# Where the |w| sums of the FFN weights are read: twenty chunks of w3 moved into the FFN, the rest spread thinner, and sixteen first pieces in flight

### What does this kernel compute?

```python
# attention: shifted keys and values, RMS norm on q and k, then a layer norm
q = _rmsnorm(x @ wq.T + bq, gq); k = _rmsnorm(x @ wk.T + bk, gk); v = x @ wv.T + bv
k_sh = k[:, idx]; v_sh = v[:, idx]                 # 16 sequence shifts
scores = einsum('cblhd,bslhd->blhsc', q_all, k_sh) * scale   # 5 channel rolls of q
attn = softmax(einsum('blhsc,c->blhs', scores, w_mix[0]))
x = _layernorm(x + einsum('blhs,bslhd->blhd', attn, v_sh) @ wo.T + bo)
# FFN with weights in {-1, 0, 1}: the threshold needs the mean of |w| over the whole matrix
def _quantize(w):                                  # w1, w2: 5632 x 2048, w3: 2048 x 5632
    gamma = jnp.mean(jnp.abs(w))
    return jnp.clip(jnp.round(w / (gamma + 1e-8)), -1.0, 1.0)
hidden = sigmoid(x @ _quantize(w1).T) * (x @ _quantize(w2).T)
x = _layernorm(x + hidden @ _quantize(w3).T)
```

### What does the change do?

- The last 20 of the 44 chunks of w3 (80 of the 528 tiles) are left out of the attention part and read in FFN chunks 0 to 3, as 40 tiles of 512 KB into a ring of their own (`gam2`), ten in each chunk; ScalarE sums them behind its hidden copies.
- The other 448 tiles: four in a slot before the scores begin (slot 25), two from there to slot 159, three from slot 160 (the output strips); the last lies in slot 197 instead of 144.
- The thresholds of w1 and w2 are made as before; that of w3 in FFN chunk 4, where all eight half chunks of w3 for chunks 0 to 3 are quantized one after another.
- The first 12 pieces are loaded into the still unused key ring `kv`, so that 16 pieces are issued at the start instead of 4.
- Attention rows coming back (`ao_in`) go to three buffers in `cst` and `pad` instead of the `gam` ring, and no longer wait for all |w| tiles.

```diff
+NSTG = 12
-GT = 528
 GB = 4
+G3 = 24
+GT = 352 + 4 * G3
+GF = 2 * (44 - G3)
+GSTEP = 4
...
-    for _i in range(0 if _busy else 4):
+    for _i in range(0 if _busy else 4 if _v < SC_FROM[0] else 2 if _v < NQ0 else 3):
...
-    if _c >= 1:
+    if _c == GSTEP:
+        FW += [(2, c, h) for c in range(GSTEP) for h in (0, 1)]
+    elif _c > GSTEP:
         FW += [(2, _c - 1, h) for h in (0, 1)]
...
+    def stg_ap(k):
+        return ap(kv, k * 512, [[1, 512]]) if k < NSTG else ap(stg, (k % 4) * 512, [[1, 512]])
...
+            if c == GSTEP:
+                e.wait_ge(ac_g2, GF)
+                e.tensor_reduce(gcol[:, 2:3], gacc[:, 352:GT + GF], AX.X, ALU.add).then_inc(dv_g, 1)
             gate(c, 0)
-            if c >= 1:
+            if c == GSTEP:
+                thresholds(2, 1, 2)
+            if c > GSTEP:
                 quant(FW_N[(2, c - 1, 0)])
             hid_low(c, 0)
-            if c >= 1:
+            if c > GSTEP:
                 quant(FW_N[(2, c - 1, 1)])
+            if c == GSTEP:
+                for i in range(GSTEP):
+                    quant(FW_N[(2, i, 0)])
+                    quant(FW_N[(2, i, 1)])
...
+                if c < GSTEP:
+                    for i in range(GF * (2 * c + hf) // (2 * GSTEP), GF * (2 * c + hf + 1) // (2 * GSTEP)):
+                        e.wait_ge(g2_ld[i % 4], 16 * (i // 4 + 1))
+                        gt = ap(gam2, (i % 4) * 1024, [[1, 1024]])
+                        e.activation(gt, gt, ACT.Abs, accum_out=gacc[:, GT + i:GT + i + 1]).then_inc(ac_g2, 1)
...
             if v == AV_END[1] + 1:
-                e.wait_ge(ac_g, GT)
-                for k in range(GB):
+                for k in range(AB):
                     ao_in(k)
...
-        for k in range(4):
+        for k in range(NSTG + 4):
             piece(k)
```

More of the change, by code:

```diff
@@ L67 @@
 RW = 22
+KVN, KVB = 3, 4
+NSTG = 12
 PARTS = [(0, 1), (2, 3)]
@@ L81, in key_groups @@
         assert tps == list(range(tps[0], tps[0] + n))
-        k = -(-n // 4)
+        k = -(-n // KVB)
         base = 0
@@ L321 @@
 NTR0 = len(TR_N)
-GT = 528
 GB = 4
+G3 = 24
+GT = 352 + 4 * G3
+GF = 2 * (44 - G3)
+GSTEP = 4
 GAM = {}
 _g = 0
-for _v in range(2, NSLOT - 34):
-    _busy = PLAN[_v]["u"] is not None and sum(1 for f in FEED if f[4] == PLAN[_v]["u"]) >= 8
-    for _i in range(0 if _busy else 4):
+for _v in range(2, NSLOT - 20):
+    _u = PLAN[_v]["u"]
+    _busy = _u is not None and sum(1 for f in FEED if f[4] == _u) >= 8
+    for _i in range(0 if _busy else 4 if _v < SC_FROM[0] else 2 if _v < NQ0 else 3):
         if _g < GT:
@@ L335 @@
 S_GAM = max(max(GAM), SM_SLOT[3]) + 1
+assert S_GAM + 2 < NSLOT - 14
 TR_BEFORE = sum(len(_s["tr"]) for _s in PLAN[:S_GAM])
@@ L339 @@
 AO_N = {k: i for i, k in enumerate(AO)}
+AB = 3
 FW = [(w, 0, h) for w in (0, 1) for h in (0, 1)]
@@ L399, in build_nc @@
     o_gacc = o[0]
-    gacc = sb("gacc", GT)
+    gacc = sb("gacc", 528)
     gcol = sb("gcol", 4)
@@ L435, in build_nc @@
     assert o_stg == o_w + RW * 2048
+    gam2 = sb("gam2", 4096, at=o_w + 2048 * 20)
     q3 = [sb("q3_%d" % i, 2048, BF16, at=o_w + 2048 * 20 + 4096 * i) for i in range(4)]
@@ L446, in build_nc @@
     c_ld = sem("c_ld")
+    stg0_ld = [sem("stg0_ld%d" % i) for i in range(NSTG)]
     stg_ld = [sem("stg_ld%d" % i) for i in range(4)]
@@ L459, in build_nc @@
     cst_ld = [sem("cst_ld%d" % i) for i in range(5)]
-    kv_ld = [sem("kv_ld%d" % i) for i in range(3)]
+    kv_ld = [sem("kv_ld%d" % i) for i in range(KVN)]
     dv_s = sem("dv_s")
@@ L467, in build_nc @@
     ao_st = [sem("ao_st%d" % i) for i in range(2)]
-    ao_ld = [sem("ao_ld%d" % i) for i in range(GB)]
+    ao_ld = [sem("ao_ld%d" % i) for i in range(AB)]
+    g2_ld = [sem("g2_ld%d" % i) for i in range(4)]
+    ac_g2 = sem("ac_g2")
     ac_g = sem("ac_g")
@@ L567, in acc_ap, with wait_stg, ao_ap @@
         return ap(acc, ds * 4096 + tb * 512, [[1, 512]])
-    def feeds_of(u):
-        return [k for k in range(NF) if FEED[k][4] == u]
+    def stg_ap(k):
+        return ap(kv, k * 512, [[1, 512]]) if k < NSTG else ap(stg, (k % 4) * 512, [[1, 512]])
+    def wait_stg(e, k):
+        if k < NSTG:
+            e.wait_ge(stg0_ld[k], 16)
+        else:
+            e.wait_ge(stg_ld[k % 4], 16 * ((k - NSTG) // 4 + 1))
+    def ao_ap(k, off, n):
+        return ap(cst, (k % AB) * 512 + off, [[1, n]]) if k % AB < 2 else pad[:, off:off + n]
     FEEDS = {u: [] for u in range(-1, NU)}
@@ L583, in build_nc @@
     KV_CNT = {}
-    kvn = [0, 0, 0]
+    kvn = [0] * KVN
     for kvi in range(8):
@@ L587, in build_nc @@
             r = kvi * NG + gi
-            kvn[r % 3] += 16
-            KV_CNT[r] = kvn[r % 3]
+            kvn[r % KVN] += 16
+            KV_CNT[r] = kvn[r % KVN]
     K_CST = {S: (0 if STRIPS[S][1] % 2 == 0 else 4) for S in range(12) if STRIPS[S][0] == "K"}
@@ L649, in tr_ao @@
                 k = AO_N[(st, tb)]
-                src, off = gam, (k % GB) * 512
-                e.wait_ge(ao_ld[k % GB], 16 * (k // GB + 1))
+                e.wait_ge(ao_ld[k % AB], 16 * (k // AB + 1))
             else:
-                src, off = ab[st % 2], tb * 512
                 if tb == 0:
@@ L659, in tr_ao @@
                 m = e.transpose(bank[6 + n % 2][:, h * 128:(h + 1) * 128],
-                                ap(src, off + h * 128, [[1, 128]]), ident[:])
+                                ao_ap(AO_N[(st, tb)], h * 128, 128) if st < 2
+                                else ap(ab[st % 2], tb * 512 + h * 128, [[1, 128]]), ident[:])
             m.then_inc(pe_tr, 1)
@@ L711, in second @@
                         e.wait_ge(dv_ev, NKQ + 32)
-                        e.wait_ge(dv_tr, NTR0 + 32)
+                        e.wait_ge(dv_g, 4)
                     for i in range(GC):
@@ L733, in _ @@
                     e.wait_ge(dv_tr, TR_BEFORE)
-                e.matmul(bank[6][:, 0:3], ones[:], gcol[:, 0:3], start=True, stop=True).then_inc(pe_g, 1)
+                e.matmul(bank[6][:, 0:2], ones[:], gcol[:, 0:2], start=True, stop=True).then_inc(pe_g, 1)
             if v < NSLOT:
@@ L743, in _ @@
                 first(c, q)
+                if c == GSTEP and q == 1:
+                    e.wait_ge(dv_g, 3)
+                    e.matmul(bank[6][:, 0:1], ones[:], gcol[:, 2:3], start=True, stop=True).then_inc(pe_g, 1)
             if c % GC == 0 and c > 0:
@@ L808, in low @@
             e.wait_ge(ac_hi, k + 1)
-            e.tensor_tensor(piece_dst(k, 1), ap(stg, (k % 4) * 512, [[1, 512]]), piece_dst(k, 0),
+            e.tensor_tensor(piece_dst(k, 1), stg_ap(k), piece_dst(k, 0),
                             ALU.subtract).then_inc(dv_lo, 1)
@@ L818, in kv_wait @@
             r = kvi * NG + gi
-            e.wait_ge(kv_ld[r % 3], KV_CNT[r])
+            e.wait_ge(kv_ld[r % KVN], KV_CNT[r])
         def score(st, i):
@@ L829, in score @@
             e.tensor_tensor(pair[:, 0:512 * n], ap(ab[st % 2], t0 * 512, [[1, 512 * n]]),
-                            ap(kv, (r % 3) * 2048 + b0 * 512, [[1, 512 * n]]), ALU.mult)
+                            ap(kv, (r % KVN) * KVB * 512 + b0 * 512, [[1, 512 * n]]), ALU.mult)
             e.drain(fusable=True)
@@ L860, in attend @@
                 m = e.scalar_tensor_tensor(
-                    dst, ap(kv, (r % 3) * 2048 + bi * 512 + h * 128, [[1, 128]]),
+                    dst, ap(kv, (r % KVN) * KVB * 512 + bi * 512 + h * 128, [[1, 128]]),
                     ap(sc, st * 512 + (t * 4 + h) * 16 + si, [[1, 1]]),
@@ L930, in quant @@
                 e.wait_ge(pe_w, NCH)
-            if w == 2 and c == 0 and h == 0:
-                e.wait_ge(dv_xr, 32)
             e.drain(fusable=True)
@@ L936, in quant, with thresholds @@
             e.scalar_tensor_tensor(dst, src, th[:, w:w + 1], qa[:], ALU.is_gt, ALU.subtract).then_inc(dv_fq, 1)
+        def thresholds(w0, n, step):
+            e.wait_ge(pe_g, step)
+            e.tensor_scalar(gcol[:, w0:w0 + n], bank[6][:, 0:n], 1.0 / (HID * DM), EPS_FFN, ALU.mult, ALU.add)
+            e.drain(fusable=True)
+            e.tensor_scalar(th[:, w0:w0 + n], gcol[:, w0:w0 + n], 0.5, None, ALU.mult)
+            e.tensor_scalar(th[:, 4 + w0:4 + w0 + n], gcol[:, w0:w0 + n], -0.5, None, ALU.mult).then_inc(dv_g, 1)
         def gate(c, hf):
@@ L965, in _ @@
             if v == S_GAM + 1:
[L966 to L970, removed]
+                thresholds(0, 2, 1)
             tb = v - (NSLOT - 8) - 2
@@ L997, in _ @@
                 e.wait_ge(ac_g, GT)
-                e.tensor_reduce(gcol[:, 0:3], ap(gacc, 0, [[176, 3], [1, 176]]), AX.X, ALU.add).then_inc(dv_g, 1)
+                e.tensor_reduce(gcol[:, 0:2], ap(gacc, 0, [[176, 2], [1, 176]]), AX.X, ALU.add).then_inc(dv_g, 1)
             if v < NSLOT:
@@ L1071, in high @@
             f = FEED[k]
-            e.wait_ge(stg_ld[k % 4], 16 * (k // 4 + 1))
+            wait_stg(e, k)
             if f[0] == "W":
@@ L1079, in high @@
                 e.wait_ge(x_sp[f[2]], 16)
```

(52 more changed lines are left out.)

### What does the profiler show before the change?

One profiled execution on the slowest core, in us unless ns is written; L12 is line 12 of the kernel. 1 busy time (PEld: TensorE's weight loads), 2 busy tenths in 40 slices (PEclk: granted clock), 3 DMA queues, 4 the chain that ended last, 5 costly groups with the idle time before them and its releaser, 6 DMA issues.

```text
span 4309.3 us, 54194 instructions; the slowest of 8 cores (4282.0 to 4309.3 us)
## 1 busy us (share of the span) xinstructions
PE 3972.5 (92%) x17922; PEld 1781.2 (41%) x17922; DVE 2647.2 (61%) x4358; ACT 949.1 (22%) x2410; POOL 167.2 (4%) x228
## 2 busy tenths in 40 slices
PE   7999699979698979787999799999999999999997
PEld 2444244424243434233444344444444444444443
DVE  5416788777878776768866654454454554454546
ACT  3432333222323232534531100000000000000000
POOL 0001000010000001011100000000000000000000
PEclk8889899989899989899999799999999999999999
DMA  7879666888688889896764131231221221321312
GB/s 232 261 207 291 215 204 195 276 260 274 187 259 260 280 277 302 275 307 197 245 232 130 40 117 59 69 96 52 88 88 59 88 83 55 98 73 56 107 59 78
DMA packets 272309, 725.21 MB, mean 168 GB/s; under 512 B 30880, under 2 KB 31136, under 8 KB 262560
## 3 DMA queue, kind: packets, MB, share of 16 engines
q1 hardware_dynamic: 192848, 476.35, 36.1%
q0 software_dynamic: 51712, 197.15, 14.0%
q10 hardware_dynamic: 27472, 48.26, 3.0%
HBM read 644.04 MB, written 77.60 MB: 167 GB/s over the span
## 4 chain that ended last, share of the span: by engine, by line
PE 60%; DVE 15%; DMA 14%; issue 4%; DVEq 4%; ACT 2%; SPq 1%; ACTq 1%; POOL 0%; POOLq 0%
PE bank L692 14%; PE bank L694 14%; PE bank L634 6%; PE bank L635 6%; PE bank L636 6%; DVE pair L829 4%; DMA gam<-w 4%; PE bank L715 3%; PE bank L717 3%; PE pair L717 3%; PE pair L715 3%; DMA kv<-k_h 3%; DMA kv<-v_h 3%; DVE sc L832 3%; DVE ab L860 2%
## 5 line engine op out<-in xcount | busy, mean ns | idle before, releaser
L634 PE MATMUL bank<-ws,xs 128*128 128x512 bf16 x3072 | 1204.4, 392 | 247.5 <-DVE ws L809 207.7
L635 PE MATMUL bank<-ws,xs 128*128 128x512 bf16 x3072 | 1204.4, 392 | 0.0
L636 PE MATMUL bank<-ws,xs 128*128 128x512 bf16 x3072 | 1202.3, 391 | 0.0
L692 PE MATMUL bank<-xs,q 128*128 128x512 bf16 x2816 | 1069.6, 380 | 1.7 <-DVE xs L814 1.7
L694 PE MATMUL bank<-xs,q 128*128 128x512 bf16 x2816 | 1069.4, 380 | 0.0
L634 PEld LDWEIGHTS bank<-ws,xs 128*128 128x128 bf16 x3072 | 307.8, 100 | 669.0 <-issue 363.5
L636 PEld LDWEIGHTS bank<-ws,xs 128*128 128x128 bf16 x3072 | 308.6, 100 | 388.6 <-issue 72.0
L635 PEld LDWEIGHTS bank<-ws,xs 128*128 128x128 bf16 x3072 | 307.5, 100 | 370.0 <-issue 62.5
L860 DVE SCALAR_TENSOR_TENSOR ab<-kv,sc,ab 128x128 f32<-128x128 f32 x1440 | 391.9, 343 | 72.6 <-DMA kv<-v_h 72.3
L692 PEld LDWEIGHTS bank<-xs,q 128*128 128x128 bf16 x2816 | 276.1, 98 | 335.2 <-issue 4.4
L694 PEld LDWEIGHTS bank<-xs,q 128*128 128x128 bf16 x2816 | 276.0, 98 | 333.3 <-issue 2.4
(11 more groups left out here) (77 smaller groups left out, 2242.6 us busy)
## 6 DMA issues: line engine op xcount, KB each, us to landing
gam<-w SPq DMA_DIRECT2D x528, 256.0 KB, 6.8
fw<-w SPq DMA_DIRECT2D x264, 512.0 KB, 4.1
kv<-k_h POOLq DMA_DIRECT2D x56, 1024.0 KB, 12.6
xs<-xs_h SPq DMA_DIRECT2D x56, 1024.0 KB, 15.1
kv<-v_h POOLq DMA_DIRECT2D x56, 1024.0 KB, 8.7
kv<-k_h POOLq DMA_DIRECT2D x40, 768.0 KB, 9.4
kv<-v_h POOLq DMA_DIRECT2D x40, 768.0 KB, 7.9
stg<-xT SPq DMA_DIRECT2D x64, 256.0 KB, 6.2
```

What stands on the lines that cost most here:

```text
L634: e.matmul(bk, xs_ap(tb, 0, j), w_ap(ci, 0), start=(i == 0), stop=False)
L635: e.matmul(bk, xs_ap(tb, 0, j), w_ap(ci, 1), start=False, stop=False)
L636: m = e.matmul(bk, xs_ap(tb, 1, j), w_ap(ci, 0), start=False, stop=(i == n - 1))
L692: e.matmul(bk, qw, ap(xs, hf * 16384 + j * 128, [[4096, 4], [1, 128]]), start=(j == 0), stop=False)
```

### What were the times without the change?

| what | value |
|---|---|
| three timed runs | 4298.12, 4811.77, 4773.84 us |
| profiled execution | 4310.88 us |
| span of its slowest core (core 5) | 4309.3 us |
| TensorE busy | 3972.5 us, 92% |
| VectorE busy | 2647.2 us, 61% |
| ScalarE busy | 949.1 us, 22% |
| data moved | 725.21 MB, mean 168 GB/s |
| chain that ended last, by engine | PE 60%, DVE 15%, DMA 14% |
| the same by line, DMA lines | `gam<-w` 4%, `kv<-k_h` 3%, `kv<-v_h` 3% |

### Faster or slower?

Slower: a run takes 2.1% more time than it did.

Undisturbed executions of the changed kernel took 4384.07, 4389.07 and 4390.59 us, those of the kernel before beside them 4297.48 and 4298.12 us. The ratio is 1.021, 95% interval 1.018 to 1.0239: the change made the kernel slower by about 2%.

A forecast was written before the change was run, and what follows sets the result against it. It took TensorE to be held back by transfers between 300 and 1860 us. Sum: 4298 − 150 + 35 + 10 − 10 = 4183, plus 15 us for collisions, 4198 us; range 4110 to 4285 us.

The forecast's parts named there:

- The gain in slots 25 to 159: Stretch 300 to 1860 us: two tiles a slot instead of four gives back 150 us of 224 us idle TensorE.
- The step that failed: Same stretch: low halves (187.6 us of TensorE waiting) come late because ScalarE stands 351.8 us waiting for |w| tiles.
- The price of the output strips: Output strips, within 1860 to 2300 us: about 96 tiles, 25 MB, added there cost about 35 us.
- The first FFN chunks: FFN: w3's 21 MB fit over four chunks; quantizing eight half chunks in chunk 4 makes TensorE wait 10 us.
- The sixteen early pieces: Start of the kernel: sixteen pieces issued early shorten it by about 10 us.
- The clock of 0.84: Start of the kernel: granted clock of 0.84, said to leave room for no more than about 10 us gain.
- The sentence on how the forecast could miss: Keys, values and VectorE's scores set the slots' pace: 50 us back, strips and FFN lose 70, about 4320 us; no separate chance.

### Why was the prediction wrong?

The prediction was 4198 us, faster; the kernel became slower, 4384 to 4391 us. The main cause is that 96 of the |w| tiles were moved into the first output strips, slots of only about 6 us each, where they lengthened 189.5 us to 253.3 us, while thinning them out in the long slots before, two in a slot instead of four, gave nothing that lasts. With only the pace put back to four tiles a slot, and all else of the change kept, the kernel took 4286 to 4291 us, a little under the 4300 us of the kernel before beside it.

**The gain in slots 25 to 159 was sized at 150 us; it was 32 us, and none of it is shown to come from the thinner pace.** The step that failed was to read ScalarE's 351.8 us of waiting for |w| tiles as the reason why TensorE's weights came late. That wait fell to 138.8 us and TensorE's wait for low halves only from 187.6 to 164.6 us. ScalarE had been early: its freed time turned up as waiting for VectorE (238.5 to 352.0 us on one eviction line). The link between the two, VectorE's wait for the high halves before it makes the low ones, was there but small, and fell by 24 us (300 to 1860 us on the slowest core, the kernel before and then the changed one):

```profile
DVE ws L809 <- ACT ws L1080: 117.1, 66, 9.0
```

```profile
DVE ws L834 <- ACT ws L1115: 93.4, 57, 4.8
```

While scores are made, the stage is set mainly by VectorE and its key loads, before and after. The chain that ended last, 330 to 1200 us on core 7 (share by line), in the kernel before and the changed one:

```profile
by line: DVE pair L829 22.2%; DMA kv<-k_h 17.8%; DVE sc L832 12.5%; issue 9.3%; DVEq L828 8.7%; DVE ab L788 7.9%; DVEq L778 3.5%; DMA stg<-wq 2.7%; DVE ws L809 2.7%; ACT ws L1080 2.2%; DVE pad L779 1.8%; DVE ev L768 1.7%; DMA stg<-wk 1.5%; 
```

```profile
by line: DVE pair L854 18.3%; DMA kv<-k_h 10.2%; DVE sc L857 9.5%; DVE ab L813 8.3%; issue 7.9%; DVEq L853 7.9%; PE bank L657 5.7%; PE bank L659 5.7%; PE bank L658 5.7%; DVEq L803 3.5%; DMA stg<-wq 2.6%; DVE ws L834 2.5%; ACT ws L1115 2.0%; 
```

No |w| tile stands among these shares in either kernel, so halving the tiles could only make key loads a little quicker (1 MB landed in 9.1 us instead of 10.7 us there): 130 tiles fewer gave 19 us, 0.15 us a tile.

In the next stage, up to the first value product, the |w| loads did hold the chain, and even there halving them gave little. Core 7, the kernel before (1197 to 1460 us) and the changed one (1193 to 1452 us):

```profile
by line: DMA gam<-w 34.1%; DVE pair L829 15.1%; DVE sc L832 11.2%; DMA kv<-k_h 9.5%; SPq L1334 7.5%; issue 5.8%; DVEq L828 4.9%; DMA stg<-wv 3.3%; ACT gam L1147 1.9%; SPq L1201 1.3%; SPq L1226 1.2%; DVE ws L809 1.0%; DVE rmat L876 0.8%; ACT
```

```profile
by line: DMA kv<-k_h 29.5%; DVE pair L854 24.8%; DVE sc L857 18.6%; DVEq L853 7.8%; issue 5.7%; DMA stg<-wv 3.6%; DVE sc L908 1.1%; DVE mx L919 1.1%; DVE mx L911 1.1%; DVEq L918 1.0%; DVE ab L813 0.9%; DVE rmat L901 0.9%; DVE sc L913 0.8%; 
```

Their 34.1%, about 90 us, left the chain, and the stage took 255.9 us instead of 262.2 us: key loads and VectorE's scores took their place. In the value stage the thin pace works against itself, because it stretches the tiles over slots that could be free of them. With four a slot and w3's 80 tiles in the FFN, the tiles end in slot 122, and the value stage takes 526.0 us with 24 tiles in it; with the thin pace it takes 549.8 us with 82, and before it took 558.0 us with 104. In all, slot 160, the first of the output strips, comes no sooner with the thin pace (1983.6, 1986.5 and 1995.6 us in three kernels that have it) than with four a slot (1988.6 us). What gain there was came from taking w3's 80 tiles out: with four tiles a slot in both cases, slot 160 comes at 2021.1 us with them and at 1988.6 us without, 26 us of it in the value stage (552.3 and 526.0 us).

**The price of the output strips was taken as 35 us; it was 64 us, and 15 us more in the second strips were not in the sum.** The direction was named, but 35 us was too small: the stage moved 43 MB in 189 us before on core 7, and 70 MB in 251 us after, at 280 GB/s with the queues busy at 0.90. At that rate the added 27 MB alone would take 97 us, so about two thirds of them were paid; the forecast had no other ground for its 35 us than the 35 us in which TensorE was idle in a wider stretch. With these tiles' loads cut to 16 of 512 columns the stage took 209.2 us, with their sums cut instead 247.7 us: transfers first, ScalarE's time second (of which that run left out about half).

The loads reach TensorE by two program orders. On core 7 ScalarE stood 48.1 us for |w| tiles in this stage (none before), VectorE waited 58.7 us for high halves instead of 15.2 us, and SyncE, which issues the weights too, stood 118.8 us until ScalarE had freed one of the four |w| buffers:

```profile
SPq L1276 <- ACT gam L1182: 118.8, 94, 10.4
```

So full queues and a ring of only four buffers, whose loads now land after 6.4 us, are both at hand; a deeper ring, or another place for the |w| loads in SyncE's order, was not tried, and how much each of the two costs stays open. TensorE, idle for more of the stage, also had a lower granted clock, 0.87 after 0.95. The Trainium skill says in "DMA: Bandwidth & Descriptors", section "Issuing engines are not separate DMA queues", that transfers started by different engines share the same 16 DMA engines and interleave; the trace agrees, since the value loads, issued by another engine, went from 7.9 to 10.2 us beside the |w| loads.

In the second strips the reason is the order of SyncE, not bandwidth. Of the last 16 |w| tiles six are issued behind the 8 MB that reload the partial sums and behind the residual rows (`ev`), for which SyncE waits. SyncE's issues on core 7 of the changed kernel (start us, us, what):

```profile
2223.30 19.43 SPq L1277 DMA_DIRECT2D gam<-w  x9
2242.99 14.04 SPq L1369 DMA_DIRECT2D acc<-p_h  x4
2257.07 5.29 SPq L1292 DMA_DIRECT2D pad<-bo  x1
2262.41 1.90 SPq L1286 DMA_DIRECT2D ev<-xn  x2
2264.41 0.57 SPq L1239 DMA_DIRECT2D stg<-wo  x1
2275.87 0.33 SPq L1286 DMA_DIRECT2D ev<-xn  x1
2276.28 1.33 SPq L1277 DMA_DIRECT2D gam<-w  x3
```

From 2242.7 us on no |w| tile is issued for 34 us; the last three follow from 2279 us. ScalarE waits for one, and TensorE, which makes the threshold in its program order, waits for the sum; waits in 2254 to 2480 us on that core, of TensorE and then of ScalarE (total us, times, longest):

```profile
PE pair L756 <- DVE gcol L1024: 17.3, 1, 17.3
...
ACT gam L1182 <- DMA gam<-w: 35.5, 4, 32.4
```

With the late loads made small this stage stayed at 224.4 us (226.5 us in the changed kernel, 211.0 us before), with ScalarE's longest wait for one still 29.9 us (TensorE's for the threshold was 11.7 us): the wait is mostly for the turn, not for the bytes. The kernel before has no such wait of TensorE in this stage.

**The first FFN chunks were taken as 10 us; they cost 15 us** (150.3 to 165.5 us; 165.5 to 167.8 us in the other kernels with w3's sum there, and 150.3 us again with it put back). This step held in its mechanism and nearly in its size: TensorE waits on core 7 about 10 us for the threshold of w3 and about 4 us for the quantized chunks. Two figures behind it were too high without changing the sum: the 21 MB were put at 190 GB/s more, while over four chunks of 39 us they are about 135 by estimate (core 7 moved 205 GB/s there, 99 before), and the two operations on a half chunk take 1.28 and 0.75 us, not twice 1.28.

**The sixteen early pieces were taken as 10 us of gain; they gave none.** Scores begin at 325.8 us before and 328.0 us after, and in the first 320 us of core 7 TensorE waits for low halves for 39 us before and 48 us after; why the pieces do not help was not followed up. The clock of 0.84 in the row that this term rested on belongs to single cores, not to the kernel: in the kernel before two of eight cores have it, in the changed kernel two others, and the rest run the start at 0.96 to 0.98. What 0.84 costs such a core, 15 to 25 us by the first score, early pieces do not give back.

**The sum** by the runs, on the median core: 32 us gained before slot 160, then 64, 15, 15 and 8 us lost, 70 us in all (4294.0 to 4364.4 us). The sentence on how the forecast could miss (50 us back, 70 lost) had the right mechanism and both sizes too kind. The slowest core lost 80 us (4309.3 to 4389.0 us): on cores 2 and 3 the granted clock fell to 0.81 from about 4160 us on (1.00 in most of that time on cores 0, 1 and 4), and their rest of the FFN took about 1745 us instead of 1715. In the two other executions (4384.07 and 4389.07 us) these two again have the lowest mean clock (0.946 to 0.948, the rest 0.953 to 0.956). It does not decide the outcome: the slowest of the other six cores took 4374 to 4379 us in the three. No core of the kernel with four tiles a slot and the same FFN shows this (1714 to 1716 us), so it is not the FFN's work alone; what brought it on stays open.

### What carries over to other kernels?

An engine's wait is a cost only if what it makes is waited for in turn: before background loads are thinned out, follow the chain of that very stage and see whether the load stands on it, and then what would take its place: here 34% of a stage's chain was |w| loads, and halving them gave 6 of 262 us. Work that fills gaps has a price by stage: here a tile of 256 KB cost 0.15 us where VectorE sets the pace (130 tiles, 19 us), 0.33 us in the value stage (80 tiles, 26 us) and 0.66 us in the short output slots (96 tiles, 64 us), so here it was better used up early than spread evenly. When a stream's last tiles move to a later stage, read which issues of that queue stand in front of them, and who waits for their sum.

### What did the runs show of the hardware that was not expected?

At a mean of 280 GB/s on core 7, with eight cores running the same stage, the queues were at 0.90 busy and the loads of values and weights took about a third to a half longer (7.9 to 10.2 us and 4.3 to 6.4 us) than at 228 GB/s and 0.72. At 210 GB/s and 0.69, with the late loads made small, they took the same as at 228 (7.8 and 4.4 us). The Trainium skill gives about 358 GB/s for each core of a pair when both stream ("HBM Reference", section "Specifications (TRN2)"); in this mix of loads of 256 KB to 2 MB the stage came to 280 GB/s on average. Single slices of 5 to 6 us reached 351 GB/s there and 406 GB/s in the kernel before, above that figure; they are too short to test it.

The mean granted clock of the first 300 us is either 0.83 to 0.87 or 0.95 to 0.99, by core and not by kernel. On core 5 of the kernel before, the lower one is a stretch at 0.81 from about 60 to 260 us; cores 2 and 3 of the changed kernel fell to the same 0.81 from about 4160 us on, while cores 0 and 1 of the same die stayed mostly at 1.00. The early stretch costs such a core some 15 to 25 us by the first score (341 and 345 us against 323 to 330 us on the other cores of the kernel before, 350 and 354 us against 321 to 331 us in the changed kernel). A single core's row is therefore not a property of the kernel; the median of eight cores is steadier.
